# Layer 0 attention: two heads' value products in the two column halves of one PSUM bank, their softmax sums as four 32-column products in a second bank

## The edit

The 65-column products of a head become 64-column products: head 0 writes partitions 0 to 63 and head 1 partitions 64 to 127 of bank 4. The order is by key tile, then head. The softmax sums are products with 32 columns of ones; the four of a group (two heads, two key tiles) write four quarters of the partitions of bank 5. The two key tiles' sums of a head are now added by VectorE ahead of the reciprocal. A memset clears the part of ET that the second key tile's sum reads in a pair's first group. The copy to YS takes 128 partitions, RB lies over 128 partitions, the division is one operation instead of two, and the transfer of the sums changes its shape (one out and two in, where it was two out and one in).

```diff
@@ -421,13 +421,12 @@
         def sums_out(yq):
             st = yq % 2
             e.wait_ge(ys, 2 * (yq + 1))
-            e.dma_start(out=sum_d[yq:yq + 1, 0:512], in_=YS[64:65, st, 0, :]
-                        ).then_inc(d_sum, 16)
-            e.dma_start(out=sum_d[yq:yq + 1, 512:1024], in_=YS[64:65, st, 1, :]
-                        ).then_inc(d_sum, 16)
-            e.wait_ge(d_sum, 32 * (yq + 1))
-            e.dma_start(out=sc[:, st, :], in_=sum_d[yq, :].rearrange("(p c) -> p c", p=128)
-                        ).then_inc(d_sc, 16)
+            e.dma_start(out=sum_d[yq], in_=YS[0:128:32, st, 1, :]).then_inc(d_sum, 16)
+            e.wait_ge(d_sum, 16 * (yq + 1))
+            for a in range(2):
+                e.dma_start(out=sc[ds(64 * a, 64), st, :, :],
+                            in_=sum_d[yq, 2 * a:2 * a + 2, :].rearrange(
+                                "r (p c) -> p r c", p=64)).then_inc(d_sc, 16)
 
         def recips_in(yq):
             st = yq % 2
@@ -438,7 +437,7 @@
             if yq:
                 e.wait_ge(y_n, yq)
             for a in range(2):
-                e.dma_start(out=RB[0:64, a, :],
+                e.dma_start(out=RB[ds(64 * a, 64), :],
                             in_=rec_d[yq, ts(a, 512)].partition_broadcast(64)
                             ).then_inc(d_rb, 16)
 
@@ -686,16 +685,23 @@
             hp, (qb, pr) = g // 20, GROUPS[g % 20]
             t.wait_ge(expd, 2 * g + 2)
             if pr >= 2 * qb:
-                t.wait_ge(msk, 2 * diagonal(g))
+                t.wait_ge(msk, 2 * diagonal(g) + hp + 1)
             if pr == 0 and g:
                 t.wait_ge(ys, 2 * (hp * 4 + qb))
-            for a in range(2):
-                for rr in range(2):
+            for rr in range(2):
+                for a in range(2):
                     kt = 2 * pr + rr
                     c = max(kt - 4 * qb, 0) * 128
-                    mm = t.matmul(BK(4 + a, c, 512)[0:65, :], VX[:, hp, kt, a, 0:65],
-                                  ET[:, g % 2, a, rr, c:512], start=(kt == 0),
-                                  stop=(kt == 4 * qb + 3), skip_group_check=True)
+                    t.matmul(BK(4, c, 512)[ds(64 * a, 64), :], VX[:, hp, kt, a, 0:64],
+                             ET[:, g % 2, a, rr, c:512], start=(kt == 0),
+                             stop=(kt == 4 * qb + 3), skip_group_check=True)
+            for rr in range(2):
+                for a in range(2):
+                    kt = 2 * pr + rr
+                    c = max(kt - 4 * qb, 0) * 128 if pr else 0
+                    mm = t.matmul(BK(5, c, 512)[ds(64 * a + 32 * rr, 32), :], ones[:, 0:32],
+                                  ET[:, g % 2, a, rr, c:512], start=(pr == 0),
+                                  stop=(pr == 2 * qb + 1), skip_group_check=True)
             mm.then_inc(pv_mm, 1)
 
         t.wait_ge(d_const, 16 * 13)
@@ -988,6 +994,8 @@
         def mask(g):
             qb, pr = GROUPS[g % 20]
             v.wait_ge(expd, 2 * g + 2)
+            if qb == 0 and pr == 0:
+                v.memset(ET[:, g % 2, :, 1, 0:128], 0.0).then_inc(msk, 1)
             for rr in range(2):
                 r = 2 * pr + rr - 4 * qb
                 blk = ET[:, g % 2, :, rr, ts(r, 128)]
@@ -1011,15 +1019,16 @@
                                        WACC[:, :], ALU.mult, ALU.add).then_inc(wmx, 1)
 
         def reciprocals(yq):
-            v.wait_ge(d_sc, 16 * (yq + 1))
-            v.reciprocal(rc[:, yq % 2, :], sc[:, yq % 2, :]).then_inc(rcp, 1)
+            v.wait_ge(d_sc, 32 * (yq + 1))
+            v.tensor_add(rc[:, yq % 2, :], sc[:, yq % 2, 0, :], sc[:, yq % 2, 1, :]
+                         ).then_inc(sca, 1)
+            v.wait_ge(sca, yq + 1)
+            v.reciprocal(rc[:, yq % 2, :], rc[:, yq % 2, :]).then_inc(rcp, 1)
 
         def divide(yq):
             hp, qb, st = yq // 4, yq % 4, yq % 2
             v.wait_ge(d_rb, 32 * (yq + 1))
-            for a in range(2):
-                op = v.tensor_mul(Y[hp][ds(64 * a, 64), ts(qb, 512)], YS[0:64, st, a, :],
-                                  RB[0:64, a, :])
+            op = v.tensor_mul(Y[hp][:, ts(qb, 512)], YS[:, st, 0, :], RB[:, :])
             op.then_inc(y_n, 1)
 
         for j in range(places(-1)):
@@ -1219,7 +1228,7 @@
             if yq >= 2:
                 s.wait_ge(y_n, yq - 1)
             for a in range(2):
-                s.copy(YS[0:65, yq % 2, a, :], BK(4 + a)[0:65, :]).then_inc(ys, 1)
+                s.copy(YS[:, yq % 2, a, :], BK(4 + a)).then_inc(ys, 1)
 
         for j in range(places(-1)):
             kind, f = place(-1, j)
```

More of the change, by code:

```diff
@@ L194, in build @@
     wmix_d = internal("wmix", [128, EC, D], BF16)
-    sum_d = internal("sums", [4 * HP, 1024])
+    sum_d = internal("sums", [4 * HP, 4, 512])
     rec_d = internal("recs", [4 * HP, 1024])
@@ L226, in build @@
     negB = nc.alloc_sbuf_tensor("negB", [128, 2 * HP], F32)
-    sc = nc.alloc_sbuf_tensor("sc", [128, 2, 8], F32)
+    sc = nc.alloc_sbuf_tensor("sc", [128, 2, 2, 8], F32)
     rc = nc.alloc_sbuf_tensor("rc", [128, 2, 8], F32)
@@ L254, in build @@
     YS = ar.place("YS", [128, 2, 2, 512], F32, 177 * KB)
-    RB = ar.place("RB", [128, 2, 512], F32, 185 * KB)
+    RB = ar.place("RB", [128, 512], F32, 185 * KB)
     TH = ar.place("TH", [128, 2, 512], F32, 189 * KB)
@@ L332, in build @@
                                             sem("y_n"))
-    wmx = sem("wmx")
+    wmx, sca = sem("wmx"), sem("sca")
     bo_mm, bo_cp = sem("bo_mm"), sem("bo_cp")
```

## What the kernel has to compute

```python
# layer 0
xn = layernorm(x)
q = rope(xn @ Wq.T + bq); k = rope(xn @ Wk.T + bk); v = xn @ Wv.T + bv   # 16 heads of 64
att = softmax(where(causal, q @ k.T / sqrt(64), -inf))
s = (att @ v) @ Wo.T + bo
g = silu(swiglu_ffn(xn))           # w_gate, w_up, w_down: 3072 x 1024
x = x + s * g
# layer 1: attention over distances, a mix of 8 adapters as feed-forward; untouched by the change
```

## Where the time went without the edit

| what | value |
|---|---|
| time, median of 3 runs | 1635.71 us (1630.89 to 1638.26) |
| profiled execution's own time / its span on the slowest core | 1634.71 / 1632.5 us |
| spans of the 8 cores | 1623.3 to 1632.5 us |
| TensorE matmul busy (PE) | 1499.7 us, 92% of the span |
| weight loads (PEld) | 652.5 us, 40% |
| VectorE (DVE) / ScalarE (ACT) | 691.2 us, 42% / 652.6 us, 40% |
| value products of layer 0, L696 | 640 products, 144.3 us busy |
| scores of layer 0, L679 | 640 products, 90.5 us busy |
| share of PE in the chain that ended last | 82% |

### One profiled run, no edit

The page is one execution under the profiler, slowest core; times in us unless marked ns, Lnnn a source line. Parts: engine busy times, 40 slices in busy tenths (PEclk is TensorE's granted clock), DMA queues, the critical chain, the costliest instruction groups (busy, mean ns, idle before and its releaser), DMA issues.

```text
span 1632.5 us, 22353 instructions; the slowest of 8 cores (1623.3 to 1632.5 us)
## 1 busy us (share of the span) xinstructions
PE 1499.7 (92%) x7382; PEld 652.5 (40%) x7382; DVE 691.2 (42%) x1217; ACT 652.6 (40%) x911; POOL 150.1 (9%) x233
## 2 busy tenths in 40 slices
PE   0999999999999999999999884558999999999998
PEld 0544444444443444444444331223454444444443
DVE  1534545546334355465532221556024001454545
ACT  0533454544444455545555441333320333533330
POOL 2001011010110111101001000235000000000000
PEclk9999999999999999999999997879999999999999
DMA  9434555555465654545565436444400000122222
GB/s 171 132 77 71 108 118 103 115 119 108 106 128 128 138 120 101 119 106 120 110 108 130 92 63 148 149 161 113 95 1 1 1 1 0 53 66 70 65 78 84
DMA packets 86898, 154.11 MB, mean 94 GB/s; under 512 B 18611, under 2 KB 24891, under 8 KB 85380
## 3 DMA queue, kind: packets, MB, share of 16 engines
q0 software_dynamic: 28496, 54.54, 21.8%
q1 hardware_dynamic: 58292, 98.15, 19.6%
HBM read 183.85 MB, written 23.33 MB: 127 GB/s over the span
## 4 chain that ended last, share of the span: by engine, by line
PE 82%; DMA 8%; DVE 3%; issue 2%; ACT 2%; SPq 1%; POOL 0%; DVEq 0%; ACTq 0%; POOLq 0%
PE PS L644 20%; PE PS L654 9%; PE PS L885 7%; PE PS L696 6%; PE PS L849 6%; PE PS L618 6%; PE PS L679 4%; PE PS L597 3%; PE PS L823 3%; PE PS L794 3%; PE PS L859 3%; PE PS L833 3%; DMA sums<-YS 2%; PE PS L757 2%; DMA recs<-rc 1%
## 5 line engine op out<-in xcount | busy, mean ns | idle before, releaser
L1213 ACT ACTIVATE ET<-PS,negB 128x1024 bf16<-128x1024 f32 (+1 forms) x320 | 311.8, 1025 | 259.3 <-PE PS L679 259.3
L644 PE MATMUL PS<-XN,WR 128*128 128x512 bf16 x1536 | 360.3, 379 | 6.5 <-DVE H L967 2.4
L644 PEld LDWEIGHTS PS<-XN,WR 128*128 128x128 bf16 x1536 | 142.4, 98 | 192.9 <-issue 39.0
L654 PE MATMUL PS<-H,WR 128*128 128x512 bf16 x768 | 182.3, 381 | 1.3 <-DVE mx L948 0.8
L696 PE MATMUL PS<-ET,VX 128*65 128x512 bf16 (+3 forms) x640 | 144.3, 348 | 6.2 <-DVE ET L994 6.2
L1202 ACT ACTIVATE TH<-PS 128x512 f32<-128x512 f32 x128 | 76.3, 597 | 171.7 <-PE PS L644 108.3
L618 PE MATMUL PS<-XN,WR 128*128 128x512 bf16 x512 | 119.2, 379 | 2.6 <-DVE nm L940 1.7
L963 DVE SCALAR_TENSOR_TENSOR PB<-TH,PS 128x512 bf16<-128x512 f32 x96 | 65.9, 687 | 122.9 <-ACT TH L1202 122.8
L849 PE MATMUL PS<-Q,K 128*128 128x512 bf16 x512 | 114.7, 379 | 1.6 <-ACT ET L1294 1.6
L885 PE MATMUL PS<-ET,VO 128*128 128x512 bf16 x512 | 114.6, 379 | 0.0
L654 PEld LDWEIGHTS PS<-H,WR 128*128 128x128 bf16 x768 | 71.0, 98 | 98.0 <-issue 22.5
(11 more groups left out here) (118 smaller groups left out, 1498.8 us busy)
## 6 DMA issues: line engine op xcount, KB each, us to landing
WLAND<-WselT SPq DMA_DIRECT2D x128, 256.0 KB, 3.9
WR<-wgb POOLq DMA_DIRECT2D x48, 256.0 KB, 3.9
WR<-wub POOLq DMA_DIRECT2D x48, 256.0 KB, 3.9
WR<-wdb POOLq DMA_DIRECT2D x48, 256.0 KB, 5.3
XL<-x SPq DMA_DIRECT2D x16, 512.0 KB, 4.4
RB<-recs SPq DMA_DIRECT2D x64, 128.0 KB, 3.3
X<-x1park SPq DMA_DIRECT2D x32, 256.0 KB, 3.6
outT<-X SPq DMA_DIRECT2D x32, 256.0 KB, 2.5
```

Source lines behind the costliest of these rows:

```text
L644: mm = t.matmul(FB(n), W[:, k, :], XN[:, k, ds(hf * 1024 + b * 512, 512)], start=(k == 0), stop=(k == EC - 1))
L654: mm = t.matmul(FB(n), W[:, k, :], H[:, hc, ts(b, 512)], start=(hc == 0), stop=(hc == HCH - 1))
L1213: s.activation(ET[:, g % 2, a, :, c0:512], PS3[:, 2 * a:2 * a + 2, c0:512], AF.Exp, bias=negB[:, 2 * hp + a:2 * hp + a + 1], scale=0.125). ...
```

## Measured

The edit cost 1.3% of the run time.

The changed kernel takes 1655.79 us (median of 4 runs, 1655.09 to 1658.6) beside 1634.53 us for the kernel before in the same comparison: ratio 1.0131, 95% interval 1.0107 to 1.0154, slower by 21 us.

A forecast was written before the change was run, and what follows sets the result against it. TensorE's queue was taken to bound layer 0's attention. Shape changes 48 us less saved stream 29 gave 19 us slower if all drain, 3 if only entering and leaving do; forecast 1646 us, range 1604 to 1672.

The forecast's parts named there:

- TensorE's queue bounds the stage: Layer 0's attention, 145 to 967 us: TensorE busy 806.91 of 822 us, so the change counts there and almost nowhere else.
- column tiles run side by side: Value products and sums: if tiles of one set overlap, a full group streams three product times instead of four, 0.65 us.
- a change of shape costs 0.10 us: TensorE's queue: price read at the row-split scores; three changes in each of 160 value groups pay 48 us.
- The stream of 1.73 us for eight full products: Full-array products ahead of the scores: 0.216 us each; they take 1.83 us to the scores' start, 0.10 more.
- a quarter of the stream, 29 us, is saved: Value groups: of about 117 us of value products before, overlapping column tiles save a quarter.
- The number, 1646 us: Forecast time of the whole changed kernel, range 1604 to 1672 us, chance of slower 0.50.
- 48 - 29 = 19 us: Value groups: cost of three shape changes each less the stream saved, 19 us slower if every change drains.
- the cases in which only two changes or none cost anything: Value groups: 3 us slower if only entering and leaving drain; 1607 us if column shapes change without a drain.

## Looking back

### Why the prediction was right, and where its number was short

The main cause of the 21 us is TensorE's loss at each change of tile shape. The change adds three per group (full to halves, halves to quarters, quarters to full) at about 0.11 us each, and this outweighs the streams that it saves. On core 1, from the first value product to the last, TensorE's time without its waits for other engines rose from 801.1 to 824.6 us, so on that core the whole loss lies in its own queue.

That TensorE's queue bounds the stage, so that only its changes count: right. VectorE's work fell by 17 us and nothing was gained; every run that moved the time had another order of TensorE's products or fewer of them. With the sums put between the two pairs of values, one change of shape more in each of 160 groups, the kernel took 1672.6 us, 17 more than the changed kernel's 1655.8. With the values put right behind the scores, one change less in all but a few groups, it took 1646.7, 9 less; longer waits of TensorE for other engines kept back some of the 17. The same move in the kernel before, where it takes no change away, gave 1637.6 beside 1635.6.

That column tiles run side by side: right. Two pairs of halves stream in about 0.44 us and four quarters in 0.22, where a single product of 512 takes 0.216. With the sums left out of 128 of the 160 groups the kernel took 1628.0 us, 0.5% under the kernel before: the halves nearly alone pay.

That a change of shape costs 0.10 us, read from the row-split scores of the kernel before and carried over to column tiles: right, a little low. (The stream of 1.73 us for eight full products, from which the 0.10 is read, does not stand in the rows that the prediction names; the trace before has it elsewhere, 1.74 us from 725.55 to 727.29.) One change more in a group cost 0.12 us in the first pair of heads, one less saved 0.106. The border between halves and quarters was the least certain of the three, since both are column shapes. It costs like the others, 0.12 us in the changed kernel. With the sums as 64-column products in the values' shape, though in their new bank, 0.02 us is lost there, 0.40 for 0.38 of stream. And where the 32-column sums are followed by 8-column products in another bank, they take 0.22 us, their stream and no more. What the runs do not tell is what TensorE does in these 0.11 us. The trace after shows the weights of the new shape loaded only as its products start (both at 739.23 or 739.24 us for the values); the weights of full-array products behind each other are loaded ahead, by some 0.2 us. The Trainium skill, in "TensorEngine Tiling (Array Packing)", Key Properties, says that changing the tiling mode, not just the tile, drains TensorE; these runs agree: a change of shape costs 0.10 to 0.12 us, a new bank alone 0.02 at most. They do not show the drain itself.

That a quarter of the stream, 29 us, is saved: slightly too much. The two key tiles of a diagonal group have different widths, and a set of four sums lasts as long as its widest, so a pair of heads streams 17,408 columns of halves and 9,216 of quarters for 34,816 before. The saving is 8,192 columns, 3.5 us a pair of heads and 28 in all. Against it stand three changes a group. The first pair, from its first scores to the next pair's, holds the values of 19 groups and 56 changes more (one of the 57 falls away beside products with 8 columns, which cost no border next to quarters). It saves 3.4 us of stream and yet takes 2.9 more (105.0 to 107.9 us): 6.3 us for 56 changes, 0.113 each.

The number, 1646 us, was short by 10, and slower had a chance of no more than one half. The step that fell short is the last one: the text's own sum for three changes, 48 - 29 = 19 us, gives 1655 us, what was measured, but the forecast was drawn down towards the cases in which only two changes or none cost anything. The rows gave no reason to price a change between column shapes under one between row shapes.

Not every group pays. In the last pair of heads ten groups have a single unit of side work. One of them takes 3.0 us before (core 0):

```profile
884.99 0.61 PE L679 MATMUL PS<-QK 64*128 64x512 bf16 x4
888.01 0.61 PE L679 MATMUL PS<-QK 64*128 64x512 bf16 x4 [0.26 <-ACT ET L1213]
```

and 3.0 us after (core 0, the same group):

```profile
902.68 0.61 PE L678 MATMUL PS<-QK 64*128 64x512 bf16 x4
905.71 0.61 PE L678 MATMUL PS<-QK 64*128 64x512 bf16 x4
```

There TensorE had waited 0.26 us for ScalarE's exponents; after, the timeline shows no such wait, and the lost time fits into its place. Against this, one wait in the same pair grew on some cores. TensorE waits for a mask that stands in VectorE's queue behind the round trip of the sums, while large loads run; core 0 waited 7.5 us before and 10.0 after, core 2 4.7 and 4.6. Whether the new shape of the transfers has a part in it was not tried.

### What to carry to other kernels

Packing small products into column or row tiles pays by the stream that it saves, and costs for each change of tile shape in TensorE's queue, the change back included; here 0.11 us, half a product of 512. Count the changes per round and the streams saved before splitting work into shapes, keep sets of one shape together, and put sets of special shapes next to each other. A set that is only one stream long, as the sums were, pays half as much again for a border of its own.

### What the runs showed of the hardware that was not expected

A short wait on TensorE cost more than its length, in the one place looked at. In the run with the values behind the scores, core 4 waited 2.02 us for an evacuation, and the four scores after it took 1.04 us where others take 0.61; the granted clock of the stretch from 563 to 567 us was 0.62, a mean of its two levels of 2.4 and 1.2 GHz (from 564.1 to 567.3 us it was 0.50, the lower one), and 1.00 in the stretch behind it (stretch, its length, the busy times of the five engines with their instructions, the granted clock, the DMA share and GB/s):

```profile
556.00:561.00 5.00, 4.84 (x29) 1.84 (x28) 1.35 (x2) 2.72 (x3) 0.53 (x1) 1.00 0.31 72
563.00:567.00 4.00, 3.69 (x12) 1.04 (x12) 1.36 (x3) 0.00 (x0) 0.00 (x0) 0.62 0.71 199
567.80:571.00 3.20, 3.20 (x20) 1.43 (x19) 1.19 (x3) 1.74 (x2) 0.41 (x1) 1.00 0.27 82
```

That group lasted 10.0 us (556.25 to 566.23), where the same group of the next pair of heads lasts 6.8 on that core: 3.2 us for a wait of 2.02.

Products with 8 and with 32 columns behind each other cost no change of shape: 0.22 us from four 32-column products to the first 8-column one, where 0.33 to 0.34 are taken to a full-array product.
